# ScalarE writes the leaky rows of a convolution straight into its paired image, in place of a buffer and four DMAs a tile

## The chip, the cores and the metric

The kernel runs on the 8 cores of one Trainium2 chip. Each core works on 2 of the 16 images by itself. The metric is the device time of the slowest core, in microseconds (us).

## What is computed

x has the shape 16 x 64 x 192 x 192 in float32. Three dynamic filters ("DDF") run one after the other, with a plain 3x3 convolution behind the first:

```python
def _ddf(x, ...):                     # one dynamic filter
    sf = normalise_over_9_taps(einsum('bchw,kc->bkhw', x, Ws) + bs)      # a filter per pixel
    h = relu(x.mean(axis=(2, 3)) @ W1.T + b1)
    cf = normalise_over_9_taps(h @ W2.T + b2)                            # a filter per channel
    return sum(patch[t] * cf[:, :, t, None, None] * sf[:, t:t + 1] for t in range(9))
out = _ddf(x, L0 ...)
out = where(out >= 0, out, 0.1 * out)                 # leaky
x = x + conv3x3(out, Wc) + bc
out = relu(_ddf(x, L1 first ...))
x = x + _ddf(out, L1 second ...)
```

The mean in the second filter is that of x + conv3x3(out): the kernel works it out from sums of out over whole images, edge rows and edge columns.

## The kernel before

An image lies in SBUF as two halves: 64 channels of the upper 96 rows in partitions 0 to 63, those of the lower 96 rows in partitions 64 to 127. A tile is 4 rows of either half (128 partitions x 768 elements), and each of the three stages of an image (ddf 0, 1, 2) runs 24 tiles, `TILES`. For each tile TensorE spreads the pixel filter of a tap over the channels (`spread`, line 1232), VectorE multiplies patch, channel scalar and spread filter (line 1076), and adds together two pairs of taps in a plain tile of stage 0 or one pair in a light one (line 971; `LIGHT` are tiles 5, 8, ... 20). GpSimd adds the rest (line 574) and leaves the total in `prod[:, par, :]`, where par is the parity of the tile.

In stage 0 ScalarE takes the leaky function of the total of tile i-1 during step i (`leaky`, line 673), into `result[:, par, :]`, and has the row sums accumulated into `stats`. The sync engine SP then moves the rows by four DMAs into img_b (`pair_rows`, line 426), in another layout, the pairs: a slot of 193 elements holds an even row in partitions 64 to 127 and an odd one beside it in partitions 0 to 63, so that a matmul over 128 partitions takes two rows of the convolution at once. `columns` (line 685) sums the outermost columns of the same tile, and for the first and the last tile an edge row and the corners as well. TensorE convolves group k, one a step, from step 3 on (`group`, line 1310, `convolve`, line 1303), in pieces between the spreads. Ahead of the first piece it waits for `paired` of two tiles. VectorE adds the results to img_a (line 984).

Beside this a chain makes the pixel filters two tiles ahead. Its order on ScalarE within step i of stage 0, written out by hand in `step` (line 704), is: `invert` (lines 601 to 608), `round_high` (616), `leaky` of tile i-1, `round_middle` (621), `columns` of tile i-1, `round_low` (626), `square` (592). TensorE takes each part out of the remainder in turn: `take_high` (line 1184) at position 5 of the nine taps, `take_middle` (line 1191) at position 7, and only then goes on to the next spread. SP writes the three parts to DRAM (line 403) and reads them back as `filters` (line 418). Its order in step i of stage 0 is `place_parts` of tile i+1, `pair_rows` of tile i-1, `write_parts` of tile i+2.

At the end of stage 0 the leaky rows and the columns of tile 23 fall in step 0 of stage 1. There VectorE multiplies without the channel scalar first, reduces `stats` (`mean`, line 886), and by way of TensorE (line 1228) and ScalarE (`deviation`, line 637) comes to the channel scalars of stage 1, without which it and ScalarE (line 671) can't go on.

The semaphores around `result` and `prod` are these. `leaky` waits for the total, for `paired` of the tile two before it (the buffer is read by the DMAs), and in tiles 0 and 1 for `stored`. `columns` waits for `leaky_done`. VectorE waits for `leaky_done` of tile i-2 before it multiplies tap 1 of tile i, as the sum that follows goes into the same `prod[:, par, :]` (line 1050).

Of the kernel before, what the change touches and what calls it, by code (L numbers as in the profile page):

```python
# [127 lines left out]
def ddf_stack_kernel(nc, x, consts_a_dram, consts_b_dram, wconv_in, wsum_in, out):  # L128
    ctx = ExitStack()
    nc.disable_value_cache = True  # L130
    with ctx:
# [6 lines left out]
        def sem(name):  # L138
            return ctx.enter_context(nc.semaphore(name))
# [43 lines left out]

        sums = sb("sums", [P, TILES])
        x_sums = sb("x_sums", [P, PIECES])
        stats = sb("stats", [P, 3, TILES])
        edges = sb("edges", [P, STATS])
        junk = sb("junk", [P, 2, 2, ROWS])
        junk_row = sb("junk_row", [P, W])
# [45 lines left out]
        x_summed = sem("x_summed")  # L235
        x_summed_dve = sem("x_summed_dve")
        edge_zeroed = sem("edge_zeroed")
        paired = [sem(f"paired{i}") for i in range(2)]
        halo_a = sem("halo_a")
        halo_b = sem("halo_b")  # L240
        filt_ready = sem("filt_ready")
# [141 lines left out]
        def _(sp):  # L383

            for primed in (normed_ready, product_ready, tile_done, leaky_done, low_ready, conv_stored, even_stored,
                           residual_joined, columns_done, x_in, pair_ready, *stored, *paired):
                sp.sem_inc(primed, PRIMED)
            sp.sem_inc(sum_step, SUM_PRIMED)
            def load(image, start, count, signal):
# [33 lines left out]
                write_parts(im, 2)  # L423

            def image_body(im, more):
                def pair_rows(i, par):


                    sp.wait_ge(leaky_done, im * TILES + i + 1 + PRIMED)
                    for half in range(HALVES):  # L430
                        tile = flat(result[half * C:(half + 1) * C, par, :])
                        for low in range(2):
                            slot = 2 * i + half * HPAIRS + low
                            dst = img_b[(1 - low) * C:(2 - low) * C, ds(slot * PITCH + 1, 2 * PITCH)]
                            sp.dma_start(dst.rearrange("p (r w) -> p r w", w=PITCH)[:, :, 0:W],
                                         tile[:, low::2, :]).then_inc(paired[par], 16)

                def ddf0_step(i, par):
                    if ahead(0, i, 1, more):
                        place_parts(im, i + 1)  # L440
                    pair_rows(i - 1, 1 - par)
                    if ahead(0, i, 2, more):
                        write_parts(im, i + 2)

                for i in range(1, TILES):
                    ddf0_step(i, i % 2)

                def keep(i):

                    t = place(1, i)  # L450

                    sp.wait_ge(conv_stored, convolved(im, t))
                    sp.dma_start(flat(y_dram[:, t * TILE:(t + 1) * TILE]),
                                 rows(img_a, t * ROWS + 1, ROWS, 1)).then_inc(y_out, 16)

                def halo(img, signal):

                    sp.dma_start(img[0:C, (HROWS + 1) * PITCH + 1:(HROWS + 1) * PITCH + 1 + W],
                                 img[C:P, PITCH + 1:PITCH + 1 + W]).then_inc(signal, 16)
                    sp.dma_start(img[C:P, 1:1 + W],  # L460
                                 img[0:C, HROWS * PITCH + 1:HROWS * PITCH + 1 + W]).then_inc(signal, 16)

                for i in range(TILES):
                    place_parts(im, TILES + i + 1)
                    if i == 0:
                        pair_rows(TILES - 1, 1)
                    if i == EARLY + 1:

                        sp.wait_ge(conv_stored, (im + 1) * GROUPS + PRIMED)
                        halo(img_a, halo_a)  # L470
                    if i == (1 - START) % TILES + 1:

                        sp.wait_ge(tile_done, finished(im, 1) + i)
                        halo(img_b, halo_b)
                    write_parts(im, TILES + i + 2)
                    keep(i)

                def store(i, par):


                    sp.wait_ge(tile_done, finished(im, 2) + i + 1)
                    sp.dma_start(out[im, i], result[:, par, :]).then_inc(stored[par], 16)

                def turn(piece):


                    sp.wait_ge(x_in, (im * PIECES + piece) * 16 + PRIMED)
                    load(im + 1, piece * PIECE, PIECE, x_in)

                def fetch(i):  # L490


                    sp.wait_ge(residual_joined, im * TILES + i - 1 + PRIMED)
                    sp.dma_start(kept[:, i % 2, :], y_dram[:, i * TILE:(i + 1) * TILE]).then_inc(kept_in[i % 2], 16)


                sp.wait_ge(product_ready, (im * PER_IMAGE + 2 * TILES) * TAPS + PRIMED)

                sp.wait_ge(y_out, (im + 1) * (TILES * 16))
                for i in range(2):  # L500

                    sp.wait_ge(residual_joined, im * TILES + PRIMED)
                    sp.dma_start(kept[:, i, :], y_dram[:, i * TILE:(i + 1) * TILE]).then_inc(kept_in[i], 16)
                piece = 0
                for i in range(TILES):
                    if ahead(2, i, 1, more):
                        place_parts(im, 2 * TILES + i + 1)
                    if 1 <= i < TILES - 1:
                        fetch(i + 1)
                    if i >= 2:  # L510
                        store(i - 2, i % 2)
                    if more and i % 3 and piece < PIECES:
                        turn(piece)
                        piece += 1
                    if ahead(2, i, 2, more):
                        write_parts(im, 2 * TILES + i + 2)
                store(TILES - 2, 0)
                if more:
                    open_image(im + 1)
                store(TILES - 1, 1)  # L520
# [64 lines left out]
        def _(act):  # L585
# [87 lines left out]
            def leaky(im, i, par):  # L673


                act.wait_ge(sum_step, added(im, 0, i + 1))

                act.wait_ge(paired[par], (im * (TILES // 2) + i // 2) * (2 * HALVES * 16) + PRIMED)
                if i < 2:

                    act.wait_ge(stored[par], im * (TILES // 2 * 16) + PRIMED)
                nc.scalar.activation(result[:, par, :], prod[:, par, :], ACT.Prelu, alpha=SLOPE,
                                     accum_out=stats[:, 0, i:i + 1]).then_inc(leaky_done, 1)

            def columns(im, i, par):


                act.wait_ge(leaky_done, im * TILES + i + 1 + PRIMED)
                tile = flat(result[:, par, :])
                if i == 0:  # L690
                    nc.scalar.activation(junk_row[0:C, :], result[0:C, par, 0:W], ACT.Copy,
                                         accum_out=edges[0:C, 3:4])
                    nc.scalar.activation(edges[0:C, 5:7].unsqueeze(1), tile[0:C, 0:1, 0::W - 1], ACT.Copy)
                if i == TILES - 1:
                    nc.scalar.activation(junk_row[C:P, :], result[C:P, par, TILE - W:TILE], ACT.Copy,
                                         accum_out=edges[C:P, 4:5])
                    nc.scalar.activation(edges[C:P, 7:9].unsqueeze(1), tile[C:P, ROWS - 1:ROWS, 0::W - 1], ACT.Copy)
                for side in range(2):
                    op = nc.scalar.activation(junk[:, par, side, :].unsqueeze(2),
                                              tile[:, :, side * (W - 1):side * (W - 1) + 1], ACT.Copy,  # L700
                                              accum_out=stats[:, 1 + side, i:i + 1])
                op.then_inc(columns_done, 1)

# [87 lines left out]
        def _(dve):  # L791
# [48 lines left out]
            for tap in range(TAPS):  # L840
                nc.vector.tensor_tensor(out=w2[:, :, tap, :], in0=w2[:, :, tap, :], in1=w2_mean,
                                        op=ALU.add).then_inc(channel_prep, 1)
            nc.vector.memset(ones[:], 1.0).then_inc(channel_prep, 1)

            dve.wait_ge(channel_prep, DDFS + 3 + TAPS)


            dve.wait_ge(prep, PREP)
# [114 lines left out]
            def image_body(im, more):  # L963
# [38 lines left out]
                for ddf in range(DDFS):  # L1002
# [12 lines left out]
                    def step(i, par, ddf=ddf, base=base):  # L1015
# [10 lines left out]
                        for pos, tap in enumerate(order(im, ddf, i)):  # L1026
# [20 lines left out]
                                dve.wait_ge(tile_done, im * (2 * TILES) + PRIMED - 1)  # L1047
                            if own and tap == 1 and (ddf == 0 and i >= 2 or ddf == 1 and i < 2):

                                dve.wait_ge(leaky_done, im * TILES + ddf * TILES + i - 1 + PRIMED)  # L1050
                            if ddf == 1 and 2 <= i < EARLY + 2 and tap == (1 if own else 0):

                                dve.wait_ge(tile_done, finished(im, 1) + i - 1)
# [83 lines left out]
        def _(pe):  # L1137
# [171 lines left out]
            def image_body(im, more, first_only=False):  # L1309
                def group(k, pieces):  # L1310

                    for piece in pieces:
                        if piece == OPENS[0]:
# [2 lines left out]


                            pe.wait_ge(even_stored, im * GROUPS + nth(k) + PRIMED)
                            for tile in ((k, k - 1) if k else (TILES - 1, TILES - 2)):

                                pe.wait_ge(paired[tile % 2],
                                           (im * (TILES // 2) + tile // 2 + 1) * (2 * HALVES * 16) + PRIMED)
                            if k == 0:

                                pe.wait_ge(edge_zeroed, im + 1)
# [186 lines left out]
```

## Time and profile before

| | |
|---|---|
| time, median of 3 runs | 1573.16 us |
| the lowest of them | 1571.18 us |
| the profiled execution | 1571.84 us |
| its span on the slowest core | 1569.8 us |
| spans of the 8 cores | 1562.1 to 1569.8 us |
| mean granted TensorE clock of the cores | 0.975 to 0.980 |
| TensorE matmul busy | 90% of the span |
| VectorE busy | 92% |
| GpSimd busy | 84% |
| ScalarE busy | 39% |

Stage 0 of the first image lies between about 52 and 335 us of the span, that of the second between about 807 and 1097 us. The busy shares are means over six stages with different limits; what sets the pace in a stage is to be read from the stretch itself.

### The profile page before, as it was taken

How to read it: one execution, taken by the hardware profiler on the slowest of the kernel's cores; microseconds unless marked ns; L12 is line 12 of the kernel's file. 1: busy time of each engine (PE TensorE's matmuls, PEld its weight loads, DVE VectorE, ACT ScalarE, POOL GpSimd, SP SyncE). 2: the span in 40 equal slices, each digit the busy share in tenths (PEclk: the TensorE clock that was granted, in tenths of full speed). 3: DMA queues.
4: the chain of work that ended last, by engine and by line, in shares of the span. 5: the costliest groups of instructions: out<-in, count | busy, mean ns of one | idle time of the engine just before them, and what ended most of it. 6: DMA issues, size and time to landing. Idle time of an engine off the chain costs nothing.

```text
span 1569.8 us, 27082 instructions; the slowest of 8 cores (1562.1 to 1569.8 us)
## 1 busy us (share of the span) xinstructions
PE 1414.9 (90%) x9739; PEld 477.3 (30%) x9739; DVE 1447.6 (92%) x1785; ACT 605.1 (39%) x1666; POOL 1317.4 (84%) x738
## 2 busy tenths in 40 slices
PE   4699999988999989999988999999799999899997
PEld 2222222223333333222222222222333333222322
DVE  5799999988999989999999999999889999899998
ACT  4433333343443334454433333333333343343432
POOL 0699999978999977777779999998789999577777
PEclk9899999988999999999999999999989999999999
DMA  8122222221222224555322222222222222233332
GB/s 252 54 61 50 51 60 51 50 58 51 64 71 77 64 71 159 171 156 187 112 75 54 58 51 52 60 51 49 59 66 66 67 68 75 87 109 106 108 111 98
DMA packets 125989, 131.08 MB, mean 84 GB/s; under 512 B 41952, under 2 KB 110304, under 8 KB 125856
## 3 DMA queue, kind: packets, MB, share of 16 engines
q1 hardware_dynamic: 125856, 129.36, 28.5%
q8 instruction: 77, 1.26, 0.3%
q14 instruction: 56, 0.46, 0.1%
HBM read 51.06 MB, written 58.98 MB: 70 GB/s over the span
## 4 chain that ended last, share of the span: by engine, by line
PE 44%; DVE 37%; issue 12%; POOL 3%; DMA 2%; ACT 1%; SPq 0%; DVEq 0%; POOLq 0%; ACTq 0%
DVE prod L1076 24%; PE acc L1203 14%; PE spread L1232 12%; PE acc L1303 8%; PE acc L1242 5%; DVE spread L1076 4%; POOL prod L574 3%; DVE prod L971 3%; PE p_chain L1171 2%; DVE acc L1076 2%; DVE img_a L984 2%; PE p_chain L1163 2%; DMA parts_dram<-parts 1%; PE p_norm L1184 1%; DVE p_norm L876 1%
## 5 line engine op out<-in xcount | busy, mean ns | idle before, releaser
L574 POOL TENSOR_TENSOR prod<-prod 128x768 f32<-128x768 f32 x734 | 1317.2, 1817 | 246.4 <-DVE prod L1076 128.2
L1076 DVE SCALAR_TENSOR_TENSOR prod<-img_a,cf,spread 128x768 f32<-128x768 f32 x705 | 691.1, 1009 | 46.4 <-PE spread L1232 35.5
L1232 PE MATMUL spread<-filters,wcopy 54*128 54x384 bf16 x2592 | 442.9, 338 | 111.3 <-DVE prod L1076 68.6
L1076 DVE SCALAR_TENSOR_TENSOR prod<-img_b,cf,spread 128x768 f32<-128x768 f32 x432 | 412.8, 1009 | 23.9 <-PE spread L1232 20.9
L1303 PE MATMUL acc<-img_b,wconv 128*64 128x384 f32 (+3 forms) x2400 | 369.7, 498 | 1.6 <-DMA img_b<-result 1.5
L1232 PEld LDWEIGHTS spread<-filters,wcopy 54*128 54x128 bf16 x2592 | 128.1, 93 | 665.1 <-issue 366.5
L1203 PE MATMUL acc<-prod,consts_a 128*128 128x384 f32 x504 | 231.8, 545 | 2.4 <-DVE acc L1076 2.4
L1242 PE MATMUL acc<-prod,consts_a 64*64 64x384 f32 x1920 | 210.0, 508 | 0.7 <-DVE prod L1076 0.7
L601 ACT ACTIVATE rstd<-p_chain,consts_a 128x192 f32<-128x192 f32 x144 | 60.6, 421 | 262.8 <-PE p_chain L1171 261.9
L616 ACT ACTIVATE parts<-p_norm 128x192 bf16<-128x192 f32 x144 | 47.7, 331 | 234.8 <-DVE p_norm L876 229.0
L1303 PEld LDWEIGHTS acc<-img_b,wconv 128*64 128x64 f32 (+1 forms) x2400 | 98.8, 134 | 88.0 <-issue 86.7
L626 ACT ACTIVATE parts<-p_norm 128x192 bf16<-128x192 f32 x144 | 47.3, 328 | 180.9 <-PE p_norm L1191 180.9
L621 ACT ACTIVATE parts<-p_norm 128x192 bf16<-128x192 f32 x144 | 47.6, 330 | 150.6 <-PE p_norm L1184 150.5
L1076 DVE SCALAR_TENSOR_TENSOR spread<-img_a,cf,spread 128x768 f32<-128x768 f32 x96 | 97.5, 1016 | 4.0 <-PE spread L1232 3.9
L1203 PEld LDWEIGHTS acc<-prod,consts_a 128*128 128x128 f32 x504 | 77.0, 191 | 48.3 <-issue 42.8
L1171 PE MATMUL p_chain<-squares,consts_a 128*128 128x192 f32 x288 | 88.1, 389 | 2.7 <-ACT squares L592 2.7
L971 DVE TENSOR_TENSOR prod<-prod,spread 128x768 f32<-128x768 f32 x90 | 84.9, 943 | 0.2
L606 ACT ACTIVATE rstd<-rstd,consts_a 128x192 f32<-128x192 f32 x144 | 65.5, 455 | 4.7
L1242 PEld LDWEIGHTS acc<-prod,consts_a 64*64 64x64 f32 x1920 | 50.4, 132 | 45.9 <-issue 44.3
L876 DVE SCALAR_TENSOR_TENSOR p_norm<-p_chain,bcol,rstd 128x192 f32<-128x192 f32 x144 | 60.3, 419 | 2.5 <-ACT rstd L608 1.7
L592 ACT ACTIVATE squares<-p_chain,bcol 128x192 f32<-128x192 f32 x144 | 60.2, 418 | 4.3 <-PE p_chain L1163 4.3
L1171 PEld LDWEIGHTS p_chain<-squares,consts_a 128*128 128x128 f32 x288 | 44.9, 195 | 50.5 <-issue 46.1
(97 smaller groups left out, 825.5 us busy)
## 6 DMA issues: line engine op xcount, KB each, us to landing
parts_dram<-parts SPq DMA_DIRECT2D x144, 144.0 KB, 1.8
img_b<-result SPq DMA_DIRECT2D x192, 96.0 KB, 2.2
y_dram<-img_a SPq DMA_DIRECT2D x48, 384.0 KB, 2.7
kept<-y_dram SPq DMA_DIRECT2D x48, 384.0 KB, 4.0
result_dram<-result SPq DMA_DIRECT2D x48, 384.0 KB, 4.5
img_a<-in_x SPq DMA_DIRECT2D x20, 772.0 KB, 7.4
filters<-parts_dram SPq DMA_DIRECT2D x288, 40.5 KB
img_a<-in_x SPq DMA_DIRECT2D x4, 869.0 KB, 7.1
```

The costliest lines, as they stand in the source:

```text
L574: nc.gpsimd.tensor_tensor(out=dst, in0=dst, in1=prod[:, slots[tap], :], op=ALU.add).then_inc(sum_step, 1)
L592: nc.scalar.activation(squares[:], p_filt, ACT.Square, bias=bcol[:, ddf:ddf + 1]).then_inc(squares_ready, 1)
L601: nc.scalar.activation(rstd[:], p_var, ACT.Ln, bias=masks[:, 3:4]).then_inc(inv_step, 1)
L606: nc.scalar.activation(rstd[:], rstd[:], ACT.Ln, bias=masks[:, 2:3]).then_inc(inv_step, 1)
L876: nc.vector.scalar_tensor_tensor(out=normed, in0=p_filt, scalar=bcol[:, ddf:ddf + 1], in1=rstd[:], op0=ALU.add, op1=ALU.mult).then_inc(nor ...
L971: nc.vector.tensor_tensor(out=flat(dst), in0=flat(prod[:, slot, :]), in1=psum_rows(spread[buf]), op=ALU.add).then_inc(pair_ready, 1)
L1076: nc.vector.scalar_tensor_tensor(out=dst, in0=patch, scalar=cf[:, min(ddf, 1), tap:tap + 1], in1=psum_rows(spread[buf]), op0=ALU.mult, op1 ...
L1171: nc.tensor.matmul(p_var, lhsT=wvar[:], rhs=squares[:], start=True, stop=True).then_inc(var_ready, 1)
L1203: return nc.tensor.matmul(psum_rows(acc, 2 * chunk, 2), lhsT=ident[:], rhs=flat(prod[:, slot, chunk * CHUNK:(chunk + 1) * CHUNK]), start=F ...
L1232: mm = nc.tensor.matmul(psum_rows(spread[(par + pos) % 2], 2 * chunk, 2), lhsT=wcopy[c, tap, :], rhs=flat(filters[c, par, :]), start=True, ...
L1242: mm = nc.tensor.matmul(acc[chunk * C:(chunk + 1) * C, half * BANK:half * BANK + CHUNK], lhsT=ident[h, h], rhs=tile[h, chunk * CHUNK:(chun ...
L1303: mm = nc.tensor.matmul(psum_rows(acc[m], 2 * odd + j, count), lhsT=weights, rhs=rows(img_b[rows_in], at, count, v), start=piece in OPENS ...
```

## The change

`leaky` becomes four activations instead of one. Each takes two of the four rows of one half (64 partitions x 384 elements) from `prod` and writes them to their place in img_b, half of them to the other 64 partitions. Each has an accumulator of its own, so `stats` has 48 columns instead of 24, and is zeroed once. `pair_rows` and the semaphore `paired` are gone, with 192 DMAs. TensorE waits for `leaky_done` where it waited for `paired`. `columns` reads the total in `prod` and takes the leaky function itself, so it no longer waits for `leaky_done`, and VectorE waits for `columns_done` before it overwrites the total. The buffer `result` stays for the output of stage 2; stage 0 no longer uses it.

```diff
-        stats = sb("stats", [P, 3, TILES])
+        stats = sb("stats", [P, 3, 2 * TILES])
...
-                    pair_rows(i - 1, 1 - par)
...
-                    if i == 0:
-                        pair_rows(TILES - 1, 1)
...
-                act.wait_ge(paired[par], (im * (TILES // 2) + i // 2) * (2 * HALVES * 16) + PRIMED)
-                if i < 2:
-
-                    act.wait_ge(stored[par], im * (TILES // 2 * 16) + PRIMED)
-                nc.scalar.activation(result[:, par, :], prod[:, par, :], ACT.Prelu, alpha=SLOPE,
-                                     accum_out=stats[:, 0, i:i + 1]).then_inc(leaky_done, 1)
+                if (im, i) == (0, 0):
+
+                    act.wait_ge(zeroed, BORDERS)
+                for half in range(HALVES):
+                    h = slice(half * C, (half + 1) * C)
+                    for low in range(2):
+                        to = slice((1 - low) * C, (2 - low) * C)
+                        slot = 2 * i + half * HPAIRS + low
+                        op = nc.scalar.activation(rows(img_b[to], slot, 2, 1), flat(prod[h, par, :])[:, low::2, :],
+                                                  ACT.Prelu, alpha=SLOPE,
+                                                  accum_out=stats[to, 0, 2 * i + half:2 * i + half + 1])
+                op.then_inc(leaky_done, 1)
 
             def columns(im, i, par):
 
-
-                act.wait_ge(leaky_done, im * TILES + i + 1 + PRIMED)
-                tile = flat(result[:, par, :])
+                tile = flat(prod[:, par, :])
...
                 for side in range(2):
                     op = nc.scalar.activation(junk[:, par, side, :].unsqueeze(2),
-                                              tile[:, :, side * (W - 1):side * (W - 1) + 1], ACT.Copy,
+                                              tile[:, :, side * (W - 1):side * (W - 1) + 1], ACT.Prelu, alpha=SLOPE,
                                               accum_out=stats[:, 1 + side, i:i + 1])
...
+            nc.vector.memset(stats[:], 0.0).then_inc(channel_prep, 1)
...
-                                dve.wait_ge(leaky_done, im * TILES + ddf * TILES + i - 1 + PRIMED)
+                                dve.wait_ge(columns_done, im * TILES + ddf * TILES + i - 1 + PRIMED)
...
-                            for tile in ((k, k - 1) if k else (TILES - 1, TILES - 2)):
-
-                                pe.wait_ge(paired[tile % 2],
-                                           (im * (TILES // 2) + tile // 2 + 1) * (2 * HALVES * 16) + PRIMED)
+                            pe.wait_ge(leaky_done, im * TILES + (k + 1 if k else TILES) + PRIMED)
```

The edge row and the corners in `columns` change in the same way, from a copy of `result` to the leaky function of `prod`.

## Rows read from the trace of the kernel before

**Rows 1.** The page's busy times of the engines.

```profile
PE 1414.9 (90%) x9739; PEld 477.3 (30%) x9739; DVE 1447.6 (92%) x1785; ACT 605.1 (39%) x1666; POOL 1317.4 (84%) x738
```

**Rows 2.** Stretches of core 1: busy us (instructions) by engine, granted clock, DMA share, GB/s.

```profile
200.00:335.00 135.00, 124.67 (x892) 39.46 (x888) 128.23 (x156) 47.12 (x158) 127.44 (x72) 1.00 0.22 53
335.00:343.00 8.00, 6.79 (x46) 2.21 (x40) 6.35 (x17) 4.09 (x15) 0.26 (x1) 0.79 0.23 49
...
1097.00:1107.00 10.00, 5.68 (x45) 1.99 (x42) 8.48 (x19) 6.53 (x18) 1.82 (x1) 1.00 0.18 39
```

**Rows 3.** Groups by line: instruction, form, count, busy us, mean ns, idle before.

```profile
L682 ACT ACTIVATE result<-prod 128x768 f32<-128x768 f32 x48 | 40.2, 838 | 14.8 <-POOL prod L574 14.8
...
L695 ACT ACTIVATE junk_row<-result 64x192 f32<-64x192 f32 x2 | 0.7, 360 | 0.1
```

**Rows 4.** Order of time, one step of stage 0: start us, us, engine, line, instruction.

```profile
216.86 0.84 ACT L682 ACTIVATE result<-prod 128x768 f32<-128x768 f32 x1
...
218.08 0.33 ACT L621 ACTIVATE parts<-p_norm 128x192 bf16<-128x192 f32 x1 [0.29 <-PE p_norm L1184]
...
217.81 2.51 SPq L435 DMA_DIRECT2D img_b<-result  x4
...
218.60 0.19 ACT L699 ACTIVATION_READ_ACCUMULATOR junk<-result 128x1 f32 x1
...
220.57 0.26 PE L1191 MATMUL p_norm<-parts,minus 128*128 128x192 bf16 x1
...
223.26 1.01 DVE L1076 SCALAR_TENSOR_TENSOR spread<-img_a,cf,spread 128x768 f32<-128x768 f32 x1
...
229.04 0.84 ACT L682 ACTIVATE result<-prod 128x768 f32<-128x768 f32 x1 [0.84 <-POOL prod L574]
...
232.69 0.26 PE L1191 MATMUL p_norm<-parts,minus 128*128 128x192 bf16 x1
```

**Rows 5.** Waits: who waited for whom, us in total, times, longest.

```profile
PE acc L1303 <- DMA img_b<-result: 1.5, 3, 0.7
  ACT junk L699: 1.2, 2
```

**Rows 6.** Order of time, the first steps of stage 0, first image.

```profile
55.90 30.53 POOL L574 TENSOR_TENSOR prod<-prod 128x768 f32<-128x768 f32 x17 [0.38 <-DVE prod L967]
...
64.94 0.85 ACT L682 ACTIVATE result<-prod 128x768 f32<-128x768 f32 x1 [2.90 <-POOL prod L574]
...
65.78 0.31 ACT L621 ACTIVATE parts<-p_norm 128x192 bf16<-128x192 f32 x1
...
66.15 0.26 PE L1191 MATMUL p_norm<-parts,minus 128*128 128x192 bf16 x1 [0.26 <-ACT parts L621]
...
67.25 1.97 DVE L1076 SCALAR_TENSOR_TENSOR prod<-img_a,cf,spread 128x768 f32<-128x768 f32 x2 [0.99 <-PE spread L1232]
...
81.08 1.51 PE L1303 MATMUL acc<-img_b,wconv 128*64 128x384 f32 x8 [0.72 <-DMA img_b<-result]
```

**Rows 7.** Chain of the end, both passages from stage 0 to 1.

```profile
335.50 0.94 ACT result L682 x2
336.45 0.45 ACT junk_row L695 x2
...
337.54 0.24 DVE edges L886
...
346.91 2.76 PE acc L1303 x8
...
1097.07 0.93 ACT result L682 x2
...
1108.31 2.76 PE acc L1303 x8
```

**Rows 8.** Groups by line of VectorE, first from 360 to 565 us, then 100 to 335.

```profile
L1076 DVE SCALAR_TENSOR_TENSOR prod<-img_a,cf,spread 128x768 f32<-128x768 f32 x172 | 168.4, 1010 | 7.7 <-PE spread L1232 3.3 <-POOL prod L574 0.3
...
L1076 DVE SCALAR_TENSOR_TENSOR prod<-img_a,cf,spread 128x768 f32<-128x768 f32 x143 | 140.4, 1007 | 10.8 <-PE spread L1232 10.6
```

More of the change, by code:

```diff
@@ L237, in ddf_stack_kernel @@
         edge_zeroed = sem("edge_zeroed")
-        paired = [sem(f"paired{i}") for i in range(2)]
         halo_a = sem("halo_a")
@@ L385, in _ @@
             for primed in (normed_ready, product_ready, tile_done, leaky_done, low_ready, conv_stored, even_stored,
-                           residual_joined, columns_done, x_in, pair_ready, *stored, *paired):
+                           residual_joined, columns_done, x_in, pair_ready, *stored):
                 sp.sem_inc(primed, PRIMED)
@@ L425, in image_body, with ddf0_step @@
             def image_body(im, more):
[L426 to L438, printed above, removed]
+                def ddf0_step(i):
                     if ahead(0, i, 1, more):
                         place_parts(im, i + 1)
-                    pair_rows(i - 1, 1 - par)
                     if ahead(0, i, 2, more):
@@ L445, in image_body @@
                 for i in range(1, TILES):
-                    ddf0_step(i, i % 2)
+                    ddf0_step(i)
                 def keep(i):
@@ L685, in columns @@
+                op.then_inc(leaky_done, 1)
             def columns(im, i, par):
-                act.wait_ge(leaky_done, im * TILES + i + 1 + PRIMED)
-                tile = flat(result[:, par, :])
+                tile = flat(prod[:, par, :])
                 if i == 0:
-                    nc.scalar.activation(junk_row[0:C, :], result[0:C, par, 0:W], ACT.Copy,
+                    nc.scalar.activation(junk_row[0:C, :], prod[0:C, par, 0:W], ACT.Prelu, alpha=SLOPE,
                                          accum_out=edges[0:C, 3:4])
-                    nc.scalar.activation(edges[0:C, 5:7].unsqueeze(1), tile[0:C, 0:1, 0::W - 1], ACT.Copy)
+                    nc.scalar.activation(edges[0:C, 5:7].unsqueeze(1), tile[0:C, 0:1, 0::W - 1], ACT.Prelu, alpha=SLOPE)
@@ L694, in columns @@
                 if i == TILES - 1:
-                    nc.scalar.activation(junk_row[C:P, :], result[C:P, par, TILE - W:TILE], ACT.Copy,
+                    nc.scalar.activation(junk_row[C:P, :], prod[C:P, par, TILE - W:TILE], ACT.Prelu, alpha=SLOPE,
                                          accum_out=edges[C:P, 4:5])
-                    nc.scalar.activation(edges[C:P, 7:9].unsqueeze(1), tile[C:P, ROWS - 1:ROWS, 0::W - 1], ACT.Copy)
+                    nc.scalar.activation(edges[C:P, 7:9].unsqueeze(1), tile[C:P, ROWS - 1:ROWS, 0::W - 1], ACT.Prelu,
+                                         alpha=SLOPE)
@@ L843, in _ @@
             nc.vector.memset(ones[:], 1.0).then_inc(channel_prep, 1)
-            dve.wait_ge(channel_prep, DDFS + 3 + TAPS)
+            nc.vector.memset(stats[:], 0.0).then_inc(channel_prep, 1)
+            dve.wait_ge(channel_prep, DDFS + 4 + TAPS)
             dve.wait_ge(prep, PREP)
```

## The prediction

> **What bounds the kernel now.** I read the page's busy times first [rows 1]. TensorE and VectorE are busy for 90% and 92% of the span, GpSimd for 84%, ScalarE for 39%. The change adds work to the engine with the most room, so it can cost time only where some other engine waits for ScalarE, and it can bring time only where something waits for the DMAs that go. Shares don't say where that is, so the next view is the table of stretches [rows 2]. In the middle of stage 0 (200 to 335 us) TensorE is busy for 124.7 of 135 us, VectorE for 128.2 and GpSimd for 127.4, ScalarE for 47.1, at full clock. Those three feed each other step by step; the pace is theirs.
>
> Then I looked for the places where a step touches the leaky rows: the order of time for a step in the middle [rows 4], for the first steps [rows 6] and for the passage to stage 1 [rows 7], and the lists of waits [rows 5]. All that TensorE waits for the DMAs into img_b is 1.5 us in three places. All that VectorE waits for the edge sums of `columns` is 1.2 us, once an image. Everything else of this work runs beside the three busy engines.
>
> **The price of the new instructions.** No instruction of the trace has 64 partitions and 384 elements. A full tile of 768 elements takes 0.838 us, an edge row of 64 partitions and 192 elements 0.36 [rows 3]. A straight line between them gives 0.36 + 192/576 x 0.478 = 0.52 us. The read of the accumulator costs nothing more as long as instructions follow each other: with the full tile at 64.94 and the next at 65.78 the step is 0.84 us, the duration itself [rows 6]. So the four take 4 x 0.52 = 2.08 us until the next instruction can start. Where that instruction waited for nothing of the leaky one this is 1.24 us later than before (2.08 - 0.84). Where it was `columns`, which waited for `leaky_done` and started after 0.95 us [rows 7], it is 1.13 later.
>
> The bounds: at least half a full tile for half the elements, 4 x 0.42 = 1.68 us; at most a full tile each, 4 x 0.84 = 3.35 us. I take 2.08, since the edge row is the one instruction here with 64 partitions, and shows that half the partitions bring neither a penalty nor a rebate. The output moves to the other 64 partitions, which no row shows; the upper bound stands for that too.
>
> The Trainium skill (ScalarE: Activation LUTs, section What ACT_TABLE_LOAD costs) gives 186 ns and 0.833 ns an element for an activation with immediate operands. By an estimate from that page the four would take 2.02 us, and the sum would be about 0.2 us smaller. The rows' own line stays in the sum.
>
> **The middle steps: nothing.** On ScalarE `round_middle`, `columns` and `round_low` are queued behind the four, and TensorE waits for the first in `take_middle`, with the next spread, and so VectorE, behind it. In the step of rows 4 the leaky one starts at 216.86, `round_middle` at 218.08, and `take_middle` only at 220.57, because TensorE gets there no earlier. With 2.08 us `round_middle` starts at 218.94 and ends at 219.27; 1.3 us are left. The tightest kind is the step in which ScalarE has waited for GpSimd: start 229.04, so `round_middle` ends at 229.04 + 2.08 + 0.33 = 231.45, and `take_middle` is at 232.69, 1.2 us later. The cover is TensorE's own queue, and it lasts until the four take about 3.3 us (3.65 less 0.33 and 0.04 for the hand-over). Behind it `columns` is 0.84 us later, ends near 219.6 where it ended at 218.79, and has until the gather of the next step but one needs the same total buffer; VectorE's new wait for `columns_done` is ahead of the multiplication at 223.26. `round_low` waits for `take_middle` anyhow.
>
> **The waits for the DMAs: -0.8 us in the middle.** SP issued four DMAs for 2.51 us behind each leaky instruction [rows 4]. The rows are now ready 2.1 us after its start, with no issue and no landing. TensorE's waits of 1.5 us go; 0.72 of them belong to the start and are counted there, 0.8 are left. SP itself sets no pace: its `write_parts` waits for ScalarE. That nothing of `result` is held for `stored` any longer frees no one either.
>
> **The start of stage 0, first image: +0.5 us.** In step 1 the total comes late, as GpSimd is a tile behind and works without a gap from 55.90 to 86.43 [rows 6]. `round_middle` then starts as soon as the leaky instruction lets it, at 65.78, TensorE is already waiting for it (0.26 us), and VectorE behind TensorE (0.99 us). Here nothing covers the 1.24 us, VectorE being in work from there on nearly without a gap. GpSimd doesn't mind: it has products in store. At 81.08 the first group of the convolution waited 0.72 us for its pairs; this wait is gone. Net 1.24 - 0.72 = +0.52. In the second image the total is early and `take_middle` isn't waiting, so there it costs nothing.
>
> **The passages from stage 0 to 1: +2.5 us.** In step 0 of stage 1 ScalarE goes from the leaky rows straight to the columns, and VectorE waits for the last of them before it reduces `stats` at 337.54. The channel scalars, the split products and all that follows hang on this chain. The 1.13 us lie bare on it. The reduction of 72 elements a partition takes 0.24 us and gets 144: at most 0.24 more, I take 0.1. Twice (1.13 + 0.1) = 2.46. The memset of `stats` falls in the start, where every engine waits for loads, and costs nothing that I can see.
>
> **Sum.** 0.52 + 2.46 - 0.8 = +2.2 us. The profiled execution took 1571.84 us for a span of 1569.8; it becomes 1574.0. The median of the runs lies 1.3 us above it, so 1575 us is my number for a median. By the bounds: with 1.68 us for the four, the start gives 0.12, the passages 1.46, together +0.8. With 3.35 us the start gives 2.51 - 0.72 = 1.8, the passages 2 x (2.40 + 0.24) = 5.3, some twelve tight steps 0.07 each, together +7.1. If the passages hid their part after all, -0.3 would be left.
>
> **Rivals.** (1) *A full tile's price for each activation*, because of the crossing of partitions or the strides: +7.1 us, 1580. Against it stands the edge row of 0.36 us. Chance 0.10.
>
> (2) *The chain of the filters becomes the bound, and the kernel is slower by over 2%*. The place is `take_middle` in every step of stage 0, the price begins where the four pass 3.3 us. 2% are 31 us, 0.65 a step over 48 steps, so the four would have to take 3.95 us, 0.99 each, more than a full tile does alone. It would take ScalarE's writes and TensorE's reads of img_b hindering each other, to give 1605 us. Nothing in the rows speaks for it. Chance 0.04.
>
> (3) *The DMAs had slowed the busy engines*, and without them every step shrinks: over 2% from 0.65 us a step, or 1542 us. VectorE's products average 1007 ns in stage 0 with these DMAs and 1010 ns in a stretch without them [rows 8]; at equal length there is nothing to win. Chance 0.04, half of it for over 2%.
> The Trainium skill (SBUF — State Buffer, section Who interferes with whom) says that DMAs never contend with a compute engine; by that rule this rival is out, and the trace agrees.
>
> (4) *The clock falls earlier in the passage*. TensorE stands still 1.1 us longer there. In the first image the granted clock of that stretch was 0.79, in the second 1.00 [rows 2]. Yet from the leaky rows to the slow group behind it the first took 11.41 us (335.50 to 346.91) and the second 11.24 [rows 7], so the fall cost 0.17 us. At most the 5.7 us of matmuls of the second passage double, and use up the 4.3 us of idle time in it: +1.4 us, 1576.5. Chance 0.05.
> The Trainium skill (TensorE: Matmul & The Clock Gate, section Part 1: The HAM clock gate) has the half clock as the state at rest, which activity lifts; by that rule a longer stand brings this case nearer; the trace agrees in one of its two passages.
>
> **Chances.** The forecast has the remaining 0.77. Its own range is 1572 to 1578. The whole range takes in the upper bound of the price and 2 us on either side, as the lowest run and the median lie 2 us apart: 1570 to 1583. Within 2%, which is about what a measurement of this kernel can tell from no change, lie the forecast, rivals 1 and 4 and half of 3: 0.94. Faster by over 2%: 0.02. Slower by over 2%: 0.04.
>
> **What would show it.** In the changed profile line 682's successor has 192 instructions of 0.5 us; 0.8 or more means rival 1. `take_middle` waits for ScalarE in step 1 of the first image alone; a wait in most steps means rival 2. The wait of VectorE's reduction for `columns` grows from 0.6 to about 1.7 us in each image. Steps of stage 0 keep their length; shorter ones mean rival 3. No DMA ends a wait of the convolution. The forecast is wrong if another engine reads or writes more slowly beside ScalarE's new writes, or if the passages have slack that the chain doesn't show.

## The result and the profile after

The changed kernel takes 1576.72 us in the median, the kernel before 1573.16. The ratio of the two is 1.0027, with a 95% interval of 1.0018 to 1.0036: slower by some 4.2 us (2.8 to 5.7). The forecast was 1575, slower by 2.2. All ratios here leave out the executions in which one die ran at a lower clock than usual.

The page of the changed kernel, its span and its busy times:

```profile
span 1575.4 us, 27084 instructions; the slowest of 8 cores (1569.5 to 1575.4 us)
...
PE 1420.0 (90%) x9739; PEld 477.6 (30%) x9739; DVE 1448.4 (92%) x1786; ACT 687.6 (44%) x1954; POOL 1317.4 (84%) x738
```

Against [rows 1] only ScalarE has more to do, 688 us for 605. VectorE and GpSimd are as busy as they were, in a span that is 5.6 us longer: they wait longer somewhere. TensorE is busy for 5 us more with the same number of matmuls. Its mean granted clock on this core is 0.972, against 0.976 on the core of [rows 1]; a part of that is told below.

The groups by line of the changed kernel: the four writes, and the reduction of the sums with VectorE's wait for it.

```profile
L669 ACT ACTIVATE img_b<-prod 64x384 f32<-64x384 f32 x192 | 100.4, 523 | 14.6 <-POOL prod L558 12.2
...
L875 DVE TENSOR_REDUCE edges<-stats 128x3 f32<-128x144 f32 x2 | 0.6, 302 | 5.0 <-ACT junk L687 5.0
```

One of the four takes 523 ns, as expected. The wait for the columns has grown from 0.6 to 2.5 us an image [rows 5]; 1.7 were expected. The reason is in the order of time, here a middle step of the changed kernel on ScalarE:

```profile
217.74 0.52 ACT L669 ACTIVATE img_b<-prod 64x384 f32<-64x384 f32 x1
218.28 0.20 ACT L669 ACTIVATION_READ_ACCUMULATOR img_b<-prod 64x1 f32 x1
218.49 0.53 ACT L669 ACTIVATE img_b<-prod 64x384 f32<-64x384 f32 x1
218.92 0.19 ACT L669 ACTIVATION_READ_ACCUMULATOR img_b<-prod 64x1 f32 x1
219.11 0.52 ACT L669 ACTIVATE img_b<-prod 64x384 f32<-64x384 f32 x1
219.54 0.18 ACT L669 ACTIVATION_READ_ACCUMULATOR img_b<-prod 64x1 f32 x1
219.74 0.52 ACT L669 ACTIVATE img_b<-prod 64x384 f32<-64x384 f32 x1
220.27 0.20 ACT L669 ACTIVATION_READ_ACCUMULATOR img_b<-prod 64x1 f32 x1
220.38 0.31 ACT L605 ACTIVATE parts<-p_norm 128x192 bf16<-128x192 f32 x1
```

From the first to `round_middle` it is 2.64 us, not 2.08. The instructions don't follow each other at their duration, but at 0.75, 0.62, 0.63 and 0.64 us. In the first and the last, whose output goes to the other 64 partitions, the read of the accumulator comes 0.53 us after the start, in the two others 0.43.

The passage from stage 0 to 1, first image, in the chain that ended last, and the step of `take_middle` in the first step (TensorE, in order of time), both of the changed kernel:

```profile
336.20 0.52 ACT img_b L669
...
338.96 0.45 ACT junk_row L682 x2
...
340.04 0.31 DVE edges L875
```

```profile
67.67 0.26 PE L1180 MATMUL p_norm<-parts,minus 128*128 128x192 bf16 x1 [0.66 <-ACT parts L605]
...
81.82 1.51 PE L1292 MATMUL acc<-img_b,wconv 128*64 128x384 f32 x8
```

The columns start 2.76 us behind the leaky rows, where it was 0.95 [rows 7], and VectorE's reduction 3.84 us behind them, where it was 2.04. In the first step TensorE waits in `take_middle`, for 0.66 us here (it came later than on the core of [rows 6], where it waited 0.26 behind a much shorter leaky instruction). No other `take_middle` of stage 0 waits like this, in either image. The first group of the convolution no longer waits.

The waits of the changed kernel have no line in which the convolution waits for a DMA or for ScalarE. To see where the time came in, take the first and last starts of three lines in either kernel. First the kernel before: the split products, the additions to img_a, the reductions.

```profile
L671 ACT ACTIVATE prod<-prod,cf x15: 920/921/937, 51.8 to 1106.5; 128x768 f32<-128x768 f32 x15
...
L984 DVE SCALAR_TENSOR_TENSOR img_a<-acc,consts_b,img_a x100: 405/610/616, 91.0 to 1136.7; 128x384 f32<-128x384 f32 x92, 128x192 f32<-128x192 f32 x8
...
L886 DVE TENSOR_REDUCE edges<-stats x2: 227/228/228, 337.5 to 1099.1; 128x3 f32<-128x72 f32 x2
```

The same of the changed kernel:

```profile
L655 ACT ACTIVATE prod<-prod,cf x15: 917/920/936, 51.5 to 1111.8; 128x768 f32<-128x768 f32 x15
...
L973 DVE SCALAR_TENSOR_TENSOR img_a<-acc,consts_b,img_a x100: 407/612/618, 91.8 to 1140.7; 128x384 f32<-128x384 f32 x92, 128x192 f32<-128x192 f32 x8
...
L875 DVE TENSOR_REDUCE edges<-stats x2: 302/302/303, 340.0 to 1104.3; 128x3 f32<-128x144 f32 x2
```

The start (51.8 to 91.0 before, 51.5 to 91.8 after) is 1.1 us longer. From there to the first reduction it is 246.5 us before and 248.2 after: 1.7 more, and 1.8 of that are the passage (3.84 - 2.04). So twenty middle steps together have lost and won nothing, within 0.1 us. The other cores say the same: their start takes 39.2 to 39.8 us before and 40.2 to 40.3 after (41.8 on one), and from there to the first reduction it is 246.5 to 246.9 us before and 248.2 to 248.3 after. The second passage again has 3.84 us. With 0.07 us more for each reduction the sum is 1.1 + 2 x 1.87 = 4.8 us, next to the 4.2 measured.

The slowest core of the changed kernel has one more loss in this profile, and it lies in none of these places. In the last steps of the first image, in stage 2, the granted clock fell. Here are 14 us of core 3, the same stretch of core 4, and that of the kernel before (core 1):

```profile
776.00:790.00 14.00, 12.35 (x84) 3.58 (x88) 10.80 (x16) 4.77 (x13) 7.98 (x5) 0.76 0.25 74
```

```profile
776.00:790.00 14.00, 11.56 (x100) 3.69 (x100) 13.60 (x19) 6.13 (x17) 10.11 (x6) 1.00 0.30 88
```

```profile
774.50:788.50 14.00, 11.57 (x100) 3.69 (x100) 13.59 (x18) 6.13 (x17) 10.21 (x6) 1.00 0.30 87
```

For part of it TensorE ran at the lower of its two levels, 1.2 GHz: eight matmuls that took 0.88 us elsewhere took 1.56. It happened on cores 0, 1, 3 and 5 of the changed kernel and on none in the profile of the kernel before. These four took 335.4 to 336.1 us from the reduction of `x_sums` for the second image to that of `stats` in it, the other four 333.0 to 333.5, and the kernel before 330.9 to 331.7. So the other four lost the 1.8 us of the passage, within 0.3, and those with the fall about 2.4 us more. TensorE did the same before it on cores 3 and 4, with waits for VectorE of 0.58 and 0.69 us, and the clock fell on one of them alone. What decides it is not shown, nor whether the change makes it more frequent: it falls there on three cores of the version below that repairs both places, and on two of the one with the sums first.

### The profile page after: what moved, and what is told of

The parts are those of the page before. It is cut to its first block, busy times and chain, and to the rows that moved or that the text cites. A ratio compares the mean times of both kernels' runs of the same rounds, so it can differ in the third digit from the quotient of the medians.

```text
span 1575.4 us, 27084 instructions; the slowest of 8 cores (1569.5 to 1575.4 us)
## 1 busy us (share of the span) xinstructions
PE 1420.0 (90%) x9739; PEld 477.6 (30%) x9739; DVE 1448.4 (92%) x1786; ACT 687.6 (44%) x1954; POOL 1317.4 (84%) x738
## 4 chain that ended last, share of the span: by engine, by line
PE 46%; DVE 37%; issue 11%; POOL 2%; ACT 2%; DMA 1%; DVEq 0%; SPq 0%; POOLq 0%; ACTq 0%
DVE prod L1065 25%; PE acc L1192 14%; PE spread L1221 12%; PE acc L1292 8%; PE acc L1231 5%; DVE spread L1065 5%; PE p_chain L1160 3%; DVE prod L960 3%; POOL prod L558 2%; PE p_chain L1152 2%; DVE img_a L973 2%; DVE acc L1065 1%; DMA parts_dram<-parts 1%; PE p_norm L1173 1%; PE acc L1165 1%
## 5 line engine op out<-in xcount | busy, mean ns | idle before, releaser
L669 ACT ACTIVATE img_b<-prod 64x384 f32<-64x384 f32 x192 | 100.4, 523 | 14.6 <-POOL prod L558 12.2
```

What stands on the lines that cost most here:

```text
L669: op = nc.scalar.activation(rows(img_b[to], slot, 2, 1), flat(prod[h, par, :])[:, low::2, :], ACT.Prelu, alpha=SLOPE, accum_out=stats[to, ...
```

## The experiments

Theory A: the loss lies in three places alone, the first step and the two passages, where something waits for ScalarE with no cover. Theory B: it is spread over the 48 steps of stage 0, by a late `round_middle` or by engines that hinder each other. Within A it was open why the four take 2.64 us.

**The sums first in the passage.**

```diff
+                if i == TILES - 1:
+                    act.wait_ge(stored[par], im * (TILES // 2 * 16) + PRIMED)
+                    nc.scalar.activation(result[:, par, :], prod[:, par, :], ACT.Prelu, alpha=SLOPE,
+                                         accum_out=stats[:, 0, 2 * i:2 * i + 1])
+                    columns(im, i, par)
                 for half in range(HALVES):
...
+                        sums_to = {} if i == TILES - 1 else {"accum_out": stats[to, 0, 2 * i + half:2 * i + half + 1]}
```

> Edit on the changed kernel: for tile 23 alone, one activation over the full tile gives the row sums (into the otherwise unused buffer), then the columns, and only then the four writes into the pairs, without accumulators. So the sums that VectorE waits for in the passage from stage 0 to 1 come as early as in the kernel before. Theory A (the loss lies bare in the two passages and the first step, as the changed profile shows 2.76 us from the first of the four to the columns against 0.95 before): the passages give back 2 x 1.8 = 3.6 us, the ratio to the kernel before falls from 1.0027 to about 1.0004, and VectorE's wait for the columns from 2.5 us back to 0.6 an image. Theory B (the loss is spread over the 48 steps of stage 0, because the four hold up round_middle or hinder other engines): the ratio stays at 1.0027, within 0.0005.

With the columns done earlier, VectorE waits for `leaky_done` instead of `columns_done` before it overwrites the total of tile 23.

Measured: 1.0005 (0.9990 to 1.0019). On ScalarE the passage now reads:

```profile
336.14 0.84 ACT L666 ACTIVATE result<-prod 128x768 f32<-128x768 f32 x1
...
337.08 0.36 ACT L687 ACTIVATE junk_row<-prod 64x192 f32<-64x192 f32 x1
...
338.15 2.13 ACT L675 ACTIVATE img_b<-prod 64x384 f32<-64x384 f32 x4
```

The columns start after 0.94 us, and the list of waits has 1.1 us for the reductions in two images in place of 5.0. From the first addition to img_a to the first reduction of `stats` every core takes 246.3 to 246.4 us, where the changed kernel took 248.2 to 248.3. For tile 23 ScalarE does more work than in the changed kernel, and the time goes down: it is the order that counts, not the amount. This is what A expected, and not what B did.

**The first step turned.**

```diff
+                early = (im, ddf, i) == (0, 0, 1)
+                if early:
+                    round_middle(m + 2)
                 if ddf == 0 and i > 0:
                     leaky(im, i - 1, 1 - par)
```

> Edit on the changed kernel: in step 1 of the first image alone round_middle is issued ahead of the four writes instead of behind them. Theory A: TensorE's wait in take_middle there (0.66 us on the slowest core, 1.8 us at most where TensorE comes earlier) and VectorE's behind it are gone, 0.7 to 1.8 us in all; ratio to the kernel before about 1.0020 (1.0016 to 1.0023). Theory B: no change, 1.0027.

Measured: 1.0024 (1.0001 to 1.0047). The interval holds both theories, so the ratio tells nothing by itself. The trace does. `round_middle` starts 0.37 us ahead of the first of the four, the wait of `take_middle` in that step is gone, and on all eight cores the start takes 39.3 to 39.6 us, where the changed kernel took 40.2 or more. That is 0.6 to 1.0 us less, at the lower end of what A has, where B has nothing. The additions to img_a on core 1, where the split products begin at 51.5:

```profile
L976 DVE SCALAR_TENSOR_TENSOR img_a<-acc,consts_b,img_a x100: 406/612/616, 90.8 to 1138.2; 128x384 f32<-128x384 f32 x92, 128x192 f32<-128x192 f32 x8
```

**Both places.**

> Both edits together, on the changed kernel. Theory A: the two savings add up, 4.3 to 5.4 us off the changed kernel, so that it ends within 0.0005 of the kernel before or slightly below it (0.9993 to 1.0000). If a part of the loss is spread over the steps (theory B), it stays above 1.0010.

Measured: 0.9996 (0.9982 to 1.0011), 1574.1 us in the median where the kernel before, in the same set, had 1574.2. B's bound of 1.0010 lies just inside the interval, so the ratio alone doesn't exclude it. The trace has both savings on every core: 39.3 to 39.6 us for the start, 246.3 to 246.4 from there to the first reduction. In the time of the slowest core the loss is back, within 2 to 3 us; the mean over the eight cores stays 1.0 us above that of the kernel before (1569.1 against 1568.1), which may be this fall of the clock; it isn't shown. The version is no faster than the kernel before that can be measured, so doing without the four DMAs a tile brings nothing that these runs can see.

**The price of the forms.** In the second image:

```diff
+                        if im == 1 and 2 <= i <= 21 and i % 4 == 1:
+                            op = nc.scalar.activation(rows(img_b[h], 2 * i + low * HPAIRS + 1 - half, 2, 1),
...
+                        if im == 1 and 2 <= i <= 21 and i % 4 == 2:
+                            op = nc.scalar.activation(flat(result[:, half, :])[:, 2 * low:2 * low + 2, :],
+                                                      flat(prod[:, par, :])[:, low::2, :], ACT.Prelu, alpha=SLOPE,
+                                                      accum_out=junk_row[:, k:k + 1])
...
+                        sums_to = {} if im == 1 and 2 <= i <= 21 and i % 4 == 3 else \
```

> A price list in one look; in the second image, tiles 2 to 21, the four writes change their form, so that part of the pairs is not the leaky rows and their sums are wrong. Tiles 4, 8, ...: as in the changed kernel. Tiles 5, 9, ...: the output stays in the input's 64 partitions. Tiles 6, 10, ...: four activations of 128 partitions and the same 384 elements into the unused buffer. Tiles 3, 7, ...: the four writes without accumulators. From the start of the first to the start of round_middle the changed kernel takes 2.64 us where 4 x 0.52 = 2.08 were expected. Theory C (the crossing costs): without crossing the span falls by about 0.2 us, since each crossing one holds its accumulator read back by 0.1. Theory D (the accumulator read between two of them costs, whatever the partitions): without accumulators about 1.8 us, 128 partitions still about 2.5. Theory E (64 partitions cost): 128 partitions 2.1 us.

The order of time on ScalarE: first (line 685) no accumulators, the first and the last of the four; then (line 673) no crossing; then (line 679) 128 partitions, the first two of four that follow alike.

```profile
864.76 0.52 ACT L685 ACTIVATE img_b<-prod 64x384 f32<-64x384 f32 x1
...
866.36 0.53 ACT L685 ACTIVATE img_b<-prod 64x384 f32<-64x384 f32 x1
866.79 0.31 ACT L605 ACTIVATE parts<-p_norm 128x192 bf16<-128x192 f32 x1
...
888.94 0.53 ACT L673 ACTIVATE img_b<-prod 64x384 f32<-64x384 f32 x1 [0.83 <-POOL prod L558]
...
889.46 0.51 ACT L673 ACTIVATE img_b<-prod 64x384 f32<-64x384 f32 x1
...
890.08 0.52 ACT L673 ACTIVATE img_b<-prod 64x384 f32<-64x384 f32 x1
...
890.60 0.51 ACT L673 ACTIVATE img_b<-prod 64x384 f32<-64x384 f32 x1
...
891.22 0.33 ACT L605 ACTIVATE parts<-p_norm 128x192 bf16<-128x192 f32 x1
...
900.13 0.51 ACT L679 ACTIVATE result<-prod 128x384 f32<-128x384 f32 x1
...
900.64 0.51 ACT L679 ACTIVATE result<-prod 128x384 f32<-128x384 f32 x1
```

128 partitions follow at 0.51 us, the duration itself, the rule that the prediction took for all forms. Two of 64 partitions in the same half follow at 0.52 as well (888.94 to 889.46). But where the next instruction works on other partitions it starts 0.62 us after the one before (889.46 to 890.08, 890.60 to 891.22). Without crossing the span is 2.28 us, without accumulators 2.03. With 128 partitions it is 2.02 to 2.11 over the steps, near the 2.1 of E. But the number of partitions isn't the cause, as two instructions of 64 partitions follow each other just as fast when they stay in one half. Crossing costs (C), by 0.36 us in all where 0.2 were expected; about 0.1 of it is that the last two of the four then write to different halves. And a change of partitions costs 0.1 each time, which none of the three had. Without accumulators 1.8 were expected (D), and it was 2.03: the four start 0.53 us apart, which is their duration, and `round_middle` 0.43 after the last, 0.10 before its end.

**One and two more activations.** The cover of the middle steps, measured by using it up (the edit with one; with two it is `range(2)`):

```diff
+                if 2 <= i <= 21:
+                    act.wait_ge(stored[par], im * (TILES // 2 * 16) + PRIMED)
+                    act.wait_ge(stored[1 - par], im * (TILES // 2 * 16) + PRIMED)
+                    for k in range(1):
+                        op = nc.scalar.activation(result[:, (par + k) % 2, :], prod[:, par, :], ACT.Prelu, alpha=SLOPE)
```

> The changed kernel with one more activation of a full tile (0.84 us, into the unused buffer) behind the four writes, in tiles 2 to 21 of either image. It measures the cover in the middle steps. Theory A: take_middle comes 3.63, 3.70 or 4.59 us after the first of the four in the three kinds of steps, and needs what stands ahead of it plus 0.37; with 2.64 + 0.84 = 3.48 the steps get longer by 0.22, 0.15 and 0, that is 0.37 per three steps, 4.9 us over the 40: ratio to the kernel before about 1.0058. Rival (ScalarE's work costs its own duration, with no cover): 40 x 0.84 = 33 us, ratio 1.024. Rival (the cover is wider than this): 1.0027 as in the changed kernel.

> The same with two more activations a tile, 1.68 us. Theory A: 4.32 + 0.37 = 4.69 us against 3.63, 3.70 and 4.59, so the steps get longer by 1.06, 0.99 and 0.10, 2.15 per three steps and 28.7 us over the 40: ratio to the kernel before about 1.021. Rival without cover: 67 us, 1.045. Rival with a wider cover: under 1.010.

Measured: 1.0036 (1.0023 to 1.0049) with one, 1.0097 (1.0082 to 1.0111) with two. Against the changed kernel that is 1.4 and 11.0 us, where 3.1 thousandths (4.9 us) and 28.7 us were expected. The changed kernel had 1.0021 in this set, with a wide interval, so these differences are good to some 2 us. The traces are sharper: from the first addition to img_a to the first reduction of `stats` the cores take 248.9 or 249.0 us with one and 253.3 to 253.5 with two, 0.6 and 5.1 us an image more than the 248.3 of the changed kernel. The rival without cover, 33 and 67 us, is out. Theory A's numbers are missed both times, and those of the rival with a wider cover fit both times: 1.0027 lies in the first interval, and 1.0097 is under 1.010, if only just and with an interval that reaches beyond. Which mechanism it is has to be read from the steps.

With one more, `round_middle` starts 3.38 us after the first of the four, and 0.74 after the additional activation:

```profile
217.26 0.52 ACT L669 ACTIVATE img_b<-prod 64x384 f32<-64x384 f32 x1
...
219.90 0.83 ACT L676 ACTIVATE result<-prod 128x768 f32<-128x768 f32 x1
220.64 0.31 ACT L605 ACTIVATE parts<-p_norm 128x192 bf16<-128x192 f32 x1
```

`take_middle` in order of time, on TensorE, in the changed kernel, with one and with two more:

```profile
185.81 0.26 PE L1180 MATMUL p_norm<-parts,minus 128*128 128x192 bf16 x1
197.95 0.26 PE L1180 MATMUL p_norm<-parts,minus 128*128 128x192 bf16 x1
210.08 0.26 PE L1180 MATMUL p_norm<-parts,minus 128*128 128x192 bf16 x1
221.32 0.26 PE L1180 MATMUL p_norm<-parts,minus 128*128 128x192 bf16 x1
```

```profile
185.39 0.26 PE L1185 MATMUL p_norm<-parts,minus 128*128 128x192 bf16 x1
197.47 0.26 PE L1185 MATMUL p_norm<-parts,minus 128*128 128x192 bf16 x1
209.60 0.26 PE L1185 MATMUL p_norm<-parts,minus 128*128 128x192 bf16 x1
221.00 0.26 PE L1185 MATMUL p_norm<-parts,minus 128*128 128x192 bf16 x1
```

```profile
187.39 0.26 PE L1185 MATMUL p_norm<-parts,minus 128*128 128x192 bf16 x1 [0.82 <-ACT parts L605]
199.49 0.26 PE L1185 MATMUL p_norm<-parts,minus 128*128 128x192 bf16 x1
211.60 0.26 PE L1185 MATMUL p_norm<-parts,minus 128*128 128x192 bf16 x1
223.72 0.26 PE L1185 MATMUL p_norm<-parts,minus 128*128 128x192 bf16 x1 [0.82 <-ACT parts L605]
```

The steps are 12.14, 12.13 and 11.24 us long in the changed kernel; 12.08, 12.13 and 11.40 with one more; 12.10, 12.11 and 12.12 with two. Only the light step, every third, gets longer: by 0.16 and by 0.88. There are six light tiles in an image, so 12 x 0.88 = 10.6 us, beside the 11.0 measured. So the cover of a single step is no wider than A had it, as 3.38 us already cost something. What is wider is the cover of three steps together: in the two other steps nothing is lost. I read this so that the delay isn't a sum over the steps, as a light step that ends 0.88 us later gives GpSimd that time to catch up. In the changed kernel ScalarE waits for GpSimd's total once in three steps (0.83 us, at 229.79). With two more it doesn't (231.35, with no wait ahead of it), the four start earlier in their step, and the work fits again.

```profile
229.79 0.52 ACT L669 ACTIVATE img_b<-prod 64x384 f32<-64x384 f32 x1 [0.83 <-POOL prod L558]
```

```profile
231.35 0.52 ACT L669 ACTIVATE img_b<-prod 64x384 f32<-64x384 f32 x1
```

**The DMAs put back**, without the waits for them:

```diff
+                    sp.wait_ge(leaky_done, im * TILES + i + 1 + PRIMED)
...
+                            sp.dma_start(again_dram[par, half, low],
+                                         rows_of[:, 0:2 * W].rearrange("p (r w) -> p r w", w=W)).then_inc(again[par], 16)
```

> The changed kernel, and SP again issues four DMAs of the old shape (64 partitions, two rows of 192) behind each leaky tile, from a constant table to DRAM scratch; nothing but SP waits for them. It gives back the traffic and SP's time without the waits. Theory A (the DMAs cost nothing but the waits for them): ratio to the kernel before 1.0027, the same as without, VectorE's products of 1.01 us and the steps of stage 0 unchanged. Rival (the traffic or SP's queue slowed the busy engines, and the change won that back): 1.004 or more.

Measured: 1.0028 (1.0016 to 1.0039), as expected. The table of stretches, from 200 to 330 us (TensorE, its weights, VectorE, ScalarE, GpSimd, clock, DMA share, GB/s), first with them, then the changed kernel:

```profile
200.00:330.00 130.00, 120.09 (x856) 37.74 (x852) 124.21 (x151) 64.36 (x220) 122.85 (x70) 1.00 0.22 54
```

```profile
200.00:330.00 130.00, 120.13 (x856) 37.86 (x854) 124.22 (x151) 64.35 (x220) 122.72 (x69) 1.00 0.07 20
```

Nearly three times the DMA traffic, and the same work done by each engine in the same 130 us. These DMAs go to DRAM. With the old target in SBUF it wasn't tried; for that [rows 8] stand, where VectorE's products are as long beside the old DMAs as without them.

**The changed kernel again**, on the chip of this set.

> The changed kernel itself, on the chip of this set, so that the other three can be compared with it there. Both theories: 1.0027, within 0.001.

Measured: 1.0021 (0.9994 to 1.0048), with a wide interval that holds 1.0027 and also no change. Its traces repeat the stretches: 40.2 to 40.3 us for the start, 248.2 to 248.3 to the first reduction.

## Why the prediction was right, and where it was not

The direction, the places and the range held: slower by less than 2%, by time lost in three places that have no cover, with the middle steps hiding the rest. The amount was about half of what it became, and by these steps:

- **The price of the new instructions** is the term that failed. The duration by the straight line was right (0.52 forecast, 0.523 us measured). That the four follow each other at their duration was not: 2.64 us against 2.08. The row that it was read from, a full tile followed by another instruction of 128 partitions, was of another form: it changed no partitions and crossed none. The bounds of 1.68 and 3.35 held it.
- **The passages** were forecast at +2.5 us. They cost 2 x 1.87 = 3.7, for the same reason. The mechanism stands, as the run with the sums first gave it back.
- **The start** was forecast at +0.5 and cost 1.1 between the two profiled cores (39.2 to 40.3 us), 0.4 to 1.1 over all pairs of cores but those with the one of 41.8. With 2.64 the forecast's own working gives 1.80 - 0.72 = 1.08.
- **The waits for the DMAs** in the middle were forecast at -0.8 us. The waits went, but the time between the start and the first passage is the same to 0.1 us, and so is the stretch of the second image to 0.3 us, the passage taken off, where the clock didn't fall. So waits of TensorE of 0.2 to 0.6 us were no loss that shows; that the next step didn't hang on them is my reading. Rows of waits were summed as if each lay on the path, and this step failed.
- **The cover of 3.3 us** lies where the runs allow it: 2.64 us was free, and 3.38 in the run with one more lengthened the light step by 0.16 us. What was wrong was what comes beyond it, in rival 2 and in the expectations of the runs: a delay was to add up step by step, and two steps of three took it up without loss.
- **Rivals.** A full tile's price (1) didn't come, at 0.523 us. (2) is far off: two more activations in 40 of the 48 steps, 4.11 us in all, cost 0.7% over the changed kernel, where the prediction had put 2% at 3.95. (3) is refuted by the DMAs put back, as far as traffic to DRAM can. (4): in the second passage the granted clock was 0.83 (1100 to 1110 us) where it had been 1.00 [rows 2], so it did fall earlier. It cost nothing there that shows: from the reduction to the slow group of the convolution it is 9.21 us (1104.27 to 1113.48), and 9.13 in the kernel before (1099.11 to 1108.24), and the longer reduction explains 0.07 of the difference. Where the clock did cost, about 2.4 us on four cores, were the last steps of the first image, which the prediction didn't look at. No run changed the clock alone.

The corrected sum, 1.1 + 3.7 + 0 = 4.8 us, lies inside the measured 2.8 to 5.7. The slowest core can add the fall of the clock to it or not, so the agreement is no proof to the tenth.

## What to carry to other kernels

An engine with room can still be the wrong place for work: ask which step waits for it with nothing beside it, in the first tiles and in the passages between stages, and there put what others wait for ahead of the rest. DMAs that nobody waited for were free here, and replacing them by an engine's time brought nothing. Price a chain of short instructions from start to start, in the very form, partitions included, and not by their durations. And compare stretches of all the cores, not only the time of the slowest: a fall of the clock elsewhere was larger than any single one of the three losses here.

## What the hardware showed that was not expected

ScalarE's activations of 384 elements with an accumulator follow each other at 0.51 us as long as they work on the same partitions, at 0.62 where the next one changes them (other input, other output, or all 128). Where the output goes to the other 64 partitions the accumulator's read starts 0.53 us after the instruction instead of 0.43, and the next followed after 0.75 or 0.64 us. The duration shows neither, it is 0.51 to 0.53 in every form. The Trainium skill (ScalarE: Activation LUTs, section What ACT_TABLE_LOAD costs) says that activations back to back overlap by about 93 ns; the runs agree for the same partitions (0.74 us from the start of a full tile of 0.83 without accumulator to the next, in the run with one more). In the form without accumulators, crossing and changing, they don't agree between the four (0.53 from start to start, the duration itself), but do behind the last, where `round_middle`, on 128 partitions, starts 0.10 us before its end. Why the one change costs the overlap and the other doesn't is open.
